# Routed feed-forward: coordinate descent over 16 columns on 32 partitions instead of one row of 512, with keys and ranks as columns

### Which function is being tuned?

```python
def coor_descent(s, n_iters, k, eps):
    logk = jnp.log(jnp.asarray(k, s.dtype))
    a0 = jnp.zeros_like(s[..., :1])
    b0 = -s
    def body(carry, _):
        a, b = carry
        a = eps * (logk - jax.nn.logsumexp((s + b) / eps, axis=-1, keepdims=True))
        b = -jax.nn.relu(s + a)
        return ((a, b), None)
    (a, b), _ = jax.lax.scan(body, (a0, b0), None, length=n_iters)
    return jnp.exp((s + a + b) / eps)

# NUM_HEAVY = 128, N_ITERS = 50, k = 144, eps = 1
light_out = feedforward(x, gamma_l, w1_l, b1_l, w2_l, b2_l)
s = jnp.einsum('bnd,d->bn', x, routing_token)
scores = coor_descent(s, N_ITERS, effective_k, EPS)
selected_scores, selected_indices = jax.lax.top_k(scores, NUM_HEAVY)
selected_scores = selected_scores + jax.lax.stop_gradient(1.0 - selected_scores)
routed = jnp.take_along_axis(x, selected_indices[..., None], axis=1)
routed_out = feedforward(routed, gamma_h, w1_h, b1_h, w2_h, b2_h)
routed_out = routed_out * selected_scores[..., None]
heavy_out = jnp.zeros_like(x).at[batch_range, selected_indices].set(routed_out)
return light_out + heavy_out

x = x + _L1_ffn_ref(_layernorm(x, axis=-1), ...)   # twice, with the gate layer between
```

### What does the change do?

The scores are laid out by one small multiplication and one matmul as 16 columns, the same on each of the four quadrants of 32 partitions. One iteration becomes three VectorE instructions: the minimum with sums along the 16 columns, the transpose of the resulting column (broadcast to 32 columns), and the sum of its 32 values, which leaves the total on every partition. One exponential serves a whole phase: the factor 1/k goes into the iteration's multiplication. The opening of the descent moves into the Feed stage, the gelu into the second phase with the table of exponential and logarithm named again behind it, and keys and weights are computed as columns of tokens; the row of keys comes from four transposes, and one comparison for each tile, with the constant "before" now a small negative offset, gives the rank. The light output is added to x before the ranks.

```diff
+    masks.append(p % 32 == f % 32)
...
-    before = (np.arange(N + 384)[None, :] < 384 + p).astype(np.float32)
+    before = np.where(np.arange(N + 384)[None, :] < 384 + p, -2.0 ** -60, 0.0).astype(np.float32)
...
+                            eng.wait_ge(fv.sem, fv.value(run, i, "tok", s))
+                            self.opening.lay_out(eng)
...
+                        if self.kind == "routed":
+                            self.opening.first_bound(eng)
...
+                    if self.kind == "routed":
+                        self.opening.place_scores(eng)
...
+        column = lambda n, rows=128: bound[0:rows, n:n + 1]
+        quad_scores = P[:, 0, 0:COLUMNS]
...
+            def first_bound(self, eng):
+                done = self.waits(eng)
+                done("routed_quad", 0)
+                eng.tensor_reduce(column(HIGHEST), quad_scores, AX.X, ALU.max).then_inc(signals["max"], 1)
+                done("max", 0)
+                eng.transpose(quad_turned, column(HIGHEST).broadcast_to([128, QUAD])).then_inc(signals["highest_turned"], 1)
+                done("highest_turned", 0)
+                eng.tensor_reduce(column(BOUND), quad_turned, AX.X, ALU.max).then_inc(signals["descent_bound"], 1)
+                done("descent_bound", 0)
+                eng.tensor_scalar(column(BOUND), column(BOUND), float(np.log(np.float32(N))) - LOGK, None, ALU.min).then_inc(signals["descent_bound"], 1)
+                self.less(eng, done, 0)
+            def less(self, eng, done, p):
+                done("descent_bound", p + 1)
+                eng.tensor_scalar(quad_less, quad_scores, column(BOUND), ABOVE, ALU.subtract, ALU.min).then_inc(signals["descent_less"], 1)
+            def lay_out(self, eng):
+                eng.tensor_tensor(spread_scores.rearrange("p (b j) -> p b j", j=TILES), each(scores[:, :], 128 // QUAD),
+                                  over(masks[:, M_HEADS, 0:128:QUAD], 128 // QUAD, TILES), ALU.mult).then_inc(signals["scores_laid_out"], 1)
+            def place_scores(self, eng):
+                self.waits(eng)("scores_laid_out", 0)
+                eng.matmul(quad_scores, masks[:, M_QUADS, :], spread_scores, start=True, stop=True).then_inc(signals["routed_quad"], 1)
             def vector(self, eng, run, base):
...
+                done = self.waits(eng)
                 eng.wait_ge(slot_free, base + SLOTS)
...
+                eng.memset(rcv(0, "u")[64:128, 2048:2560], 1.0).then_inc(signals["ones"], 1)
+                n = 0
                 for p, m in enumerate(PHASES):
+                    done("exp", p)
                     for t in range(m):
...
+                        if t:
+                            done("descent_step", 3 * n - 1)
+                        eng.scalar_tensor_tensor(out=quad_clipped, in0=quad_raised, scalar=column(SUM) if t else 2.0 ** 30, in1=one_in_k[:, :], op0=ALU.min, op1=ALU.mult,
+                                                 accum_out=column(PART)).then_inc(signals["descent_step"], 1)
+                        done("descent_step", 3 * n)
+                        eng.transpose(quad_turned, column(PART).broadcast_to([128, QUAD])).then_inc(signals["descent_step"], 1)
+                        done("descent_step", 3 * n + 1)
+                        eng.tensor_reduce(column(SUM), quad_turned, AX.X, ALU.add).then_inc(signals["descent_step"], 1)
+                        n += 1
+                    done("log", p)
+                    eng.tensor_scalar(column(BOUND), column(LOG), column(BOUND), OFFSET, ALU.add, ALU.subtract).then_inc(signals["descent_bound"], 1)
+                    if p + 1 < len(PHASES):
+                        self.less(eng, done, p + 1)
+                done("descent_bound", len(PHASES) + 1)
+                eng.tensor_scalar(ranks[:, LESS, :], scores[:, :], column(BOUND), 0.0, ALU.subtract, ALU.min).then_inc(signals["routed_less"], 1)
+                done("routed_less", 0)
+                eng.scalar_tensor_tensor(out=ranks[:, KEY, :], in0=ranks[:, LESS, :], scalar=-2.0 ** -25, in1=ranks[:, LESS, :], op0=ALU.is_lt, op1=ALU.mult)\
+                    .then_inc(signals["routed_key"], 1)
+                done("down", 0)
+                eng.tensor_tensor(tiles_of(x, 0, 0), tiles_of(x, 0, 0), heads(P[:, 7, :], TILES), ALU.add).then_inc(signals["added"], 1)
+                done("routed_weight", 0)
+                eng.tensor_scalar(ranks[:, REST, :], ranks[:, WEIGHT, :], -1.0, 1.0, ALU.mult, ALU.add).then_inc(signals["rest"], 1)
+                done("rest", 0)
+                eng.tensor_tensor(ranks[:, WEIGHT, :], ranks[:, REST, :], ranks[:, WEIGHT, :], ALU.add).then_inc(signals["routed_weighed"], 1)
+                done("routed_key", 0)
+                done("routed_row", 0)
                 for j in range(TILES):
...
+                    ins = eng.scalar_tensor_tensor(out=compared[:, j, :], in0=P[:, 2, :], scalar=ranks[:, KEY, j:j + 1], in1=before[:, 384 - 128 * j:384 - 128 * j + N],
+                                                   op0=ALU.subtract, op1=ALU.is_gt, accum_out=ranks[:, RANK, j:j + 1])
+                ins.then_inc(signals["routed_rank"], 1)
+                done("routed_weighed", 0)
+                done("routed_rank", 0)
+                eng.scalar_tensor_tensor(out=ranks[:, SCALE, :], in0=ranks[:, RANK, :], scalar=float(KEEP), in1=ranks[:, WEIGHT, :], op0=ALU.is_lt, op1=ALU.mult)\
+                    .then_inc(signals["scaled"], 1)
+                done("scaled", 0)
+                done("added", 0)
                 for k in range(TILES):
-                    ins = eng.scalar_tensor_tensor(out=x[:, k, :], in0=P[:, 6, 128 * k:128 * k + 128], scalar=weight[:, k:k + 1], in1=x[:, k, :],
+                    ins = eng.scalar_tensor_tensor(out=x[:, k, :], in0=P[:, 6, 128 * k:128 * k + 128], scalar=ranks[:, SCALE, k:k + 1], in1=x[:, k, :],
                                                    op0=ALU.mult, op1=ALU.add)
                 ins.then_inc(slot_free, TILES)
             def scalar(self, eng, run, base):
+                done = self.waits(eng)
                 eng.preload_act_table_set("natural_log_exp_and_others")
...
+                for p in range(len(PHASES)):
+                    done("descent_less", p)
+                    eng.activation(quad_raised, quad_less, ACT.Exp, bias=descent_offset[:, :]).then_inc(signals["exp"], 1)
+                    if p == 1:
                         for c, n in enumerate(RPART):
...
+                            done("gated", c)
+                            eng.activation(routed_hidden(c, n), P[0:n, 3 + c, :], ACT.Gelu, bias=fb1[0:n, c:c + 1]).then_inc(signals["gelu"], 1)
+                        eng.preload_act_table_set("natural_log_exp_and_others")
+                    done("descent_step", 3 * PHASE_ENDS[p] + 2)
+                    eng.activation(column(LOG), column(SUM), ACT.Ln).then_inc(signals["log"], 1)
+                done("routed_key", 0)
+                eng.activation(ranks[:, WEIGHT, :], ranks[:, KEY, :], ACT.Exp).then_inc(signals["routed_weight"], 1)
             def pool(self, eng, run, base):
                 pass
             def tensor(self, eng, run, base):
+                done = self.waits(eng)
                 eng.wait_ge(slot_free, base + SLOTS)
-                for j in range(TILES):
-                    ins = eng.transpose(P[0:1, 0, 128 * j:128 * j + 128], scores[:, j:j + 1], eye)
-                ins.then_inc(descent_in, 1)
                 for c in range(5):
-                    eng.matmul(P[:, 3 + c, :], fw1[:, 128 * c:128 * c + 128], batch(feedT, 0, 0), start=True, stop=True).then_inc(rt.tick(f"h{c}", 0), 1)
-                eng.wait_ge(ra.sem, ra.value(run, 0, "gelu4", 0))
+                    eng.matmul(P[:, 3 + c, :], fw1[:, 128 * c:128 * c + 128], feedT[:, 0, :], start=True, stop=True).then_inc(signals["gated"], 1)
+                done("ones", 0)
+                done("gelu", 4)
                 for b in range(TILES):
                     u = lambda c, n: rcv(0, "u")[0:n, 512 * c + 128 * b:512 * c + 128 * b + 128]
                     eng.matmul(P[:, 7, 128 * b:128 * b + 128], u(4, LIGHT + 1), fw2[0:LIGHT + 1, 4, :], start=True, stop=True)
@@ -1500,14 +1508,11 @@
                     for c in range(4):
                         eng.matmul(heavy, u(c, 128), fw2[:, c, :], start=c == 0, stop=False)
                     ins = eng.matmul(heavy, ones_row[:, :], fb2[:, :], start=False, stop=True)
...
+                ins.then_inc(signals["down"], 1)
+                done("routed_key", 0)
+                for j in range(TILES):
+                    ins = eng.transpose(P[:, 2, 128 * j:128 * j + 128], ranks[:, KEY, j:j + 1].broadcast_to([128, 128]), eye)
+                ins.then_inc(signals["routed_row"], 1)
...
-            for k in range(PHASE):
-                eng.memset(phase_bias[:, k:k + 1], k * LOGK)
+            eng.memset(descent_offset[:, :], OFFSET)
+            eng.memset(one_in_k[:, :], 1.0 / FETCH)
```

(83 more changed lines are left out.)

### What did one profiled run look like?

How to read it: one execution, slowest core, us unless ns; L and a number is a source line. 1 busy time by engine, 2 the same in 40 slices (tenths; PEclk the granted TensorE clock), 3 DMA queues, 4 the chain that set the end, 5 groups by cost and what they waited for, 6 DMA issues and landing times.

```text
span 875.1 us, 19196 instructions; the slowest of 8 cores (867.6 to 875.1 us)
## 1 busy us (share of the span) xinstructions
PE 542.8 (62%) x7840; PEld 410.3 (47%) x7852; DVE 583.7 (67%) x1411; ACT 388.8 (44%) x939; POOL 181.8 (21%) x201
## 2 busy tenths in 40 slices
PE   4899667775776568767758995531366555452511
PEld 2799435643562246635734674330365454441410
DVE  4996589959863697589665664687488133127786
ACT  2222256544550265356435663784053321121982
POOL 4462362023201431062110000000142202220000
PEclk9999667988796678989986998655577555555655
DMA  7430000000000000000000000000000000000000
GB/s 173 134 107 1 1 0 1 2 0 1 1 1 0 0 1 2 1 1 1 1 0 1 1 2 1 0 0 0 1 1 4 5 4 4 4 4 1 0 1 12
DMA packets 12606, 10.49 MB, mean 12 GB/s; under 512 B 6519, under 2 KB 11238, under 8 KB 12390
## 3 DMA queue, kind: packets, MB, share of 16 engines
q1 hardware_dynamic: 12518, 9.26, 4.0%
HBM read 9.00 MB, written 0.26 MB: 11 GB/s over the span
## 4 chain that ended last, share of the span: by engine, by line
PE 37%; DVE 32%; ACT 15%; issue 12%; POOL 1%; DMA 1%; SPq 0%; DVEq 0%; POOLq 0%; ACTq 0%
ACT arena L1472 7%; PE P L1739 6%; PE P L472 5%; PE P L1334 3%; ACT arena L742 3%; PE P L1719 3%; PE P L1320 3%; PE P L881 2%; DVE small L607 2%; DVE arena L602 2%; DVE arena L628 2%; DVE small L638 2%; DVE arena L601 1%; PE P L889 1%; DVE arena L613 1%
## 5 line engine op out<-in xcount | busy, mean ns | idle before, releaser
L1739 PE MATMUL P<-arena 32*32 32x17 f32 x3840 | 63.3, 207 | 47.1 <-issue 46.9
L1739 PEld LDWEIGHTS P<-arena 32*32 32x32 f32 x3840 | 58.7, 145 | 48.0 <-issue 47.9
L1428 DVE TENSOR_SCALAR_CACHE_REDUCE arena<-arena,route 1x512 f32<-1x512 f32 x90 | 66.0, 733 | 3.2
L1472 ACT ACTIVATE arena<-arena,phase_bias 1x512 f32<-1x512 f32 x98 | 60.9, 706 | 11.3 <-DVE arena L1423 11.2
L1682 ACT ACTIVATE arena<-P 128x136 f32<-128x136 f32 x60 | 17.3, 288 | 97.1 <-PE P L1739 97.1
L229 POOL TENSOR_TENSOR small<-small,minus_half 128x4 f32<-128x4 f32 x11 | 11.1, 1012 | 224.5 <-DVE small L940 216.2
L472 PE MATMUL P<-arena 128*128 128x128 f32 (+1 forms) x448 | 53.5, 277 | 5.0 <-issue 3.1
L472 PEld LDWEIGHTS P<-arena 128*128 128x128 f32 x448 | 51.7, 192 | 6.8 <-issue 4.7
L742 ACT ACTIVATE arena<-P,small 128x128 f32<-128x128 f32 x128 | 45.0, 382 | 5.4 <-DVE small L638 5.2
L1040 PE MATMUL P<-masks,arena 128*128 128x128 f32 x40 | 10.2, 403 | 56.4 <-DVE arena L979 29.6
L1250 ACT ACTIVATE arena<-P,small 128x128 f32<-128x128 f32 (+3 forms) x64 | 30.1, 524 | 19.8 <-DVE small L1177 19.8
(11 more groups left out here) (328 smaller groups left out, 1625.0 us busy)
## 6 DMA issues: line engine op xcount, KB each, us to landing
wqkv<-in_L_ffn_wqkv SPq DMA_DIRECT2D x1, 1536.0 KB
gwa<-in_gates_a SPq DMA_DIRECT2D x1, 1088.0 KB, 5.0
turnt<-in_rope SPq DMA_DIRECT2D x2, 512.0 KB, 8.1
masks<-in_masks SPq DMA_DIRECT2D x1, 896.0 KB, 7.7
w<-in_L_ffn_w SPq DMA_DIRECT2D x1, 682.0 KB
wwo<-in_L_ffn_wo SPq DMA_DIRECT2D x1, 512.0 KB
fw<-in_routed_w SPq DMA_DIRECT2D x1, 320.0 KB
x<-in_x SPq DMA_DIRECT2D x1, 256.0 KB, 3.2
```

The costliest lines, as they stand in the source:

```text
L1428: link(eng.tensor_scalar(clipped[:, t % 2, :], raised[:, done % PHASE, :], 1.0 if t == 0 else route[:, SUM:SUM + 1], 0.0, ALU.min, ALU.add ...
L1472: eng.activation(raised[:, done % PHASE, :], less_base[:, :], ACT.Exp, bias=phase_bias[0:1, t:t + 1]).then_inc(scaled, 1)
L1739: ins = eng.matmul(bank_[rows, b], g_turned[rows, g % TURNED_SLOTS, at, place - 1], g_prefix[rows, TILE_BLOCKS * j + b, place - 1], start= ...
```

### How long did it take before?

| | before |
|---|---|
| median of 3 runs | 879.41 us (875.79 to 880.02) |
| time of the profiled execution | 876.87 us |
| its span, slowest core (all: 867.6 to 875.1) | 875.1 us |
| VectorE busy | 583.7 us, 67% |
| TensorE busy | 542.8 us, 62% |
| ScalarE busy | 388.8 us, 44% |
| minimum with sum over the row, L1428, 90 of 98 | 66.0 us, 733 ns each |
| exponentials of the row, L1472, 98 | 60.9 us, 706 ns each |
| granted clock of TensorE, mean of the core | 0.739 |
| first routed stage: first iteration to last addition to x | 552.8 to 614.9 us |

### What did the forecast say?

Each routed stage was taken as one dependent chain: opening 3.3, iterations 37.7, boundaries 3.5, way to ranks 2.4, comparisons and scale 3.0, sum 49.9 us. Saving 17.5 us per stage, 35 in all, gave 844 us, range 836 to 853.

### What happened to the run time?

The edit saved 4.0% of the run time.

| | before | after |
|---|---|---|
| median | 877.6 us (4 runs, 875.38 to 880.02) | 842.09 us (4 runs, 839.2 to 844.82) |
| ratio of after to before, 95% interval | | 0.9603 [0.956, 0.9645] |
| time of the profiled execution | 876.87 us | 844.43 us |
| its span, slowest core | 875.1 us | 842.3 us |
| stretch from the feed's last multiplication to the first heavy addition, first and second routed stage | 67.41, 67.40 us | 47.98, 47.97 us |

What follows compares the result with a forecast made beforehand.

Steps and rivals of the forecast that it cites:

- The iterations themselves gain next to nothing.: In each routed stage's descent: an iteration goes from 0.78 to about 0.77 us, 49 of them taking 37.7 us.
- three short links: In each new iteration: transpose 0.32 us until its reader starts, multiply with row sums 0.24, sum over 32 columns 0.22.
- A phase boundary 1.15 us instead of 2.4 (5.2 at the first).: Between descent phases: with both functions in one hand-named table and 16 columns, 1.15 us each, three times 3.5 us.
- If the automatic table loads stay, some 5 to 8 us come back.: At exponential and logarithm on ScalarE: automatic table loads remaining would return 5 to 8 us of the gain; no chance given.
- The other terms of the sum: Around the iterations: opening 3.3 us, last sum to ranks 2.4 us, four comparisons and the scale 3.0 us.
- The sum: Feed's last multiplication to last additions to x: 49.9 us, 17.5 us less per routed stage, 35 us in all.

### Why the prediction held, and where a step was off

The prediction put the time at 844 us in a range of 836 to 853 us; it came out at 842.1 us. The main cause of the 35.5 us is outside the iterations: of the 19.4 us that each routed stage lost (67.4 to 48.0 us), the phase boundaries gave 6.5 us, the way from the last sum to the first comparison 4.5 us, the ranks 3.5 us and the opening 3.3 us, and the 49 iterations only 1.6 us. Most of that does not need the narrow layout of the iterations: with one exponential a phase, the common table and the gelu moved, but the row of 512 kept, the kernel took 868.0 us (ratio 0.9887, interval 0.9845 to 0.993); with keys and ranks as columns besides, 856.3 us (0.976, interval 0.9719 to 0.9801). The rest, 14.2 us of time (16.7 us by the two stretches), came with the 16 columns and the earlier opening: 3.3 us a stage at the opening, 4.2 us in iterations and boundaries, 1.0 us on the way out.

- **"The iterations themselves gain next to nothing."** Right in kind. The prediction put three short links at 0.32, 0.24 and 0.22 us and the iteration at about 0.77 us (they add up to 0.78). Three short instructions that wait for one another took 0.746 us against 0.778 us for one over 512 elements. The term mis-sized was the transpose: it was put at 0.32 us until its reader starts, from the gate stage, and took 0.24 us in the kernel after; the minimum with sums took 0.28 us instead of 0.24, the sum of 32 columns 0.22 us as put. So 0.746 instead of 0.77 us, 1.2 us a stage. Why the same transpose of a broadcast column holds its reader 0.08 us longer in the gate stage was not tried.
- **The price of a short link.** The Trainium skill, "VectorE: DVE Perf Modes", section "The TRN2 errata", gives (N+151)/0.96 ns for a float32 tensor_tensor; at 16 elements this is an estimate of 174 ns from that page. The trace agrees: the 128x16 tensor_tensor that lays out the scores took 0.17 us. That is why far fewer elements bought so little: the kernel before took 0.67 us for the maximum over its row of 512, and the kernel after takes 0.19 us for a sum over 32 columns, a sixteenth of the elements in more than a quarter of the time.
- **"A phase boundary 1.15 us instead of 2.4 (5.2 at the first)."** Right: 1.13 us. At the first boundary before, the logarithm waited 1.5 us for the end of gelu and then 1.28 us for its own table, and the exponential for another table. Gelu with its table load now runs from 565.9 to 570.2 us, under the second phase.
- **"If the automatic table loads stay, some 5 to 8 us come back."** Too much. Without the common table behind gelu each stage grew by 1.5 us, 3 us in all by the stretches: two boundaries a stage grew by 0.76 us each, as 0.5 us of each load hides under two VectorE instructions. The first boundary kept the common table in that run; with all three boundaries at this price it would be 4.6 us, an estimate from these figures, still under 5. The Trainium skill, "ScalarE: Activation LUTs", section "What ACT_TABLE_LOAD costs", has 1283 ns for the load and 1380 ns of drain with it, at every switch to a different set; the trace agrees on the load (1.28 us), but no drain of that length shows: from the logarithm's end to the exponential's start it was 1.32 us with the load between them. The measured 1.3 us decides here.
- **The other terms of the sum.** From the feed's last multiplication to the first minimum 3.3 us were forecast and 3.1 us measured, from the last sum to the first comparison 2.4 and 2.2 us, from there to the first heavy addition 3.0 and 3.1 us.
- **The sum.** 49.9 us were forecast for the stretch and 48.0 us measured, so the two stages gave 38.9 us and not 35. The time shows 35.5 us, because the rest of the kernel was longer in the runs of the kernel after: the mean span of the eight cores less the two stretches was 737.8 to 741.2 us in its four runs, against 736.6 us in the profiled run of the kernel before and 732.4 to 737.2 us in seven later runs of it. Nothing shows this as a price of the change: the kernel without the common table behind gelu and the one that makes the first bound in the routed stage carry the same change, and in their one run each the rest took 735.3 and 736.2 us. Why it was longer in those four runs stays open. So there was luck in the total: 4 us more gained in the stretches than forecast, and a median of before that fell from 879.4 to 877.6 us with a fourth run, against some 3 us lost in the rest, leave 842.1 us beside the forecast of 844.

On the slowest core of the two profiled executions a part of this is seen in the granted clock. Columns are stretch and length in us, busy us (and count) of PE, PEld, DVE, ACT and POOL, then the granted clock of TensorE, the DMA share and GB/s. Before:

```profile
300.00:400.00 100.00, 69.17 (x575) 46.63 (x580) 81.75 (x151) 52.95 (x157) 33.07 (x33) 0.86 0.00 1
```

and after, on the same core:

```profile
300.00:400.00 100.00, 77.37 (x574) 51.20 (x574) 80.13 (x149) 51.33 (x152) 32.35 (x33) 0.72 0.00 1
```

As many matmuls (574 against 575) kept TensorE busy 77 instead of 69 us at 0.72 instead of 0.86 of the clock. The clock does not account for the whole: averaged over a run and its eight cores it was 0.745 to 0.760 in the four runs of the kernel after and 0.755 and 0.760 in the two single runs named above.

### What carries over to other kernels?

This long serial loop on one partition was not cured by spreading its data (0.746 against 0.778 us for an iteration): the fixed part of each dependent instruction decided, so count links times fixed cost first, and look for the gain at the places where the loop changes engines, tables or layouts. Two functions that take turns on ScalarE belong in one table, named by hand behind whatever else loads one (each boundary without it cost 0.76 us more here), and long side work belongs in a phase that can cover it. When a part is serial and off TensorE, measure it as a stretch from the timeline: it repeats within hundredths of a microsecond where the whole time spreads over several.

### What did the runs show that was not expected?

- The routed stretch is the same on all eight cores and in both stages within 0.04 us (67.39 to 67.43 us before, 47.96 to 47.98 us after), while the same executions differ by up to 11 us in when the first stretch begins (541.7 to 552.6 us after, 541.3 to 546.4 us before).
- Taking 90 of 98 exponentials off ScalarE, 706 ns each, changed the iteration on VectorE from 0.778 to 0.785 us, with an instruction that also reads a second row. In the kernel before itself, the last iterations of a phase, when all its exponentials were made (586.55 to 588.10 us), took 0.78 us each too: the two engines had run side by side at no visible price.
- A transpose of a broadcast column freed its reader after 0.24 us in the descent and after 0.32 us in the gate stage, at the same 0.21 us of length.
